# A transformer block with distance bias and routed experts on eight cores: values ahead of the first maxima, fillers in two more places, routing in three pieces

## The chip, the cores and the metric

The kernel runs on the eight cores of one Trainium2 chip. The same program runs on all of them with different data; no core waits for another. The metric is the time in device microseconds of the slowest core.

## The reference

A block of two halves, each added to its input, on x of 4 x 1024 tokens with 128 features:

```python
x = x + attention(layernorm(x))
x = x + experts(layernorm(x))

# attention: 16 heads of 8 features
scores = q @ k.T / sqrt(8)
scores = scores + bias[h, t - s]
out = softmax(scores) @ v
out = out @ w_out + b_out

# bias: rel = sign(t - s) * log1p(|t - s|); relu(rel * w1 + b1) @ w2 + b2

# experts: 8, hidden size 256, two per token
top, idx = top_k(x @ router_w.T, 2)
g = sigmoid(top); g = g / (sum(g) + 1e-10)
out += g_e * ((silu(x @ w_gate[e]) * (x @ w_up[e])) @ w_down[e])
```

Every expert is computed for every token; the weight g_e is zero where the expert was not chosen.

## The kernel before, in words

Each core takes 512 queries of one sequence of the batch with all 1024 keys of that sequence. All orders on the engines are written out by hand, with semaphores between them; each engine works strictly in the order of its program.

**Start.** TensorE runs IDLE = 13 fillers (`keep_busy`: each a product of the identity matrix with itself, its result unused; in fp32 each shows as two matmuls in the trace). Then it makes the distance bias: one matmul, the transpose of its partial maxima (`bmax_ps`), and a small matmul that spreads the maximum of each head (`btop_ps`). VectorE takes these maxima between its layer-norm statistics. SP stores the bias rows to HBM and loads from there, for each head, a table of 128 shifted rows (`load_tab`, into `tab`).

**Preparations.** x comes in three groups of 512 tokens: the first keys (0), the queries (1) and the second keys (2). For each group TensorE transposes the normalised x (`transpose_x`, L814), ScalarE copies it from PSUM (`copy_xt`), and TensorE projects it to K or Q (`project`, L820). The order is transpose 0, project 0, transpose 1, project 1, transpose 2, project 2. The values are projected apart (`project_values`, L827): those of the first keys behind project 2, those of the second keys behind the third maximum of head 0. VectorE adds their bias and writes them to `vall` (`values`, L597) at step VALUES_AT = 1 of the head loop. Each fp32 Q and K is split in three bf16 planes by ScalarE and VectorE (`first_k`, `first_rest`, `second`, `last_plane`). SP stores the planes to HBM and loads them rearranged, head by head, into `qst` and `kst`. For heads 0 and 1 TensorE picks the rows itself (`pick_rows`, L836).

**The maxima.** Each head has four `score_max` (L881: two matmuls of 512 columns, 72 rows), one for each 128 queries, into one of two pairs of PSUM banks. VectorE adds the table and takes the row maximum (`take_max`, L662). GpSimd splits the maxima in two bf16 parts (`split_maxima`), TensorE transposes these (`transpose_shift`, L928), and ScalarE copies them behind the rows of `qst` (`copy_shift`, L514), so that the later score matmuls subtract the maximum themselves.

**The head loop.** 128 steps g, eight per head u; step k covers 128 keys. A step is: `score_exp` (L899, one matmul of 512 columns, 98 rows) into one of two banks, the exponential on ScalarE (L537), the product with the exponential of the table (`etab`, made by ScalarE in two halves, `make_etab`, L510) on GpSimd or VectorE (L416, L688; `FIRST_BY` says which in head 0: MMMDDDMM, M for GpSimd and D for VectorE), and the product with the values (`values_product`, L920), six steps later. In a step called "P" (one per head from head 1 on) a second matmul (L903) adds the bias in PSUM and no product is needed. TensorE works in groups of four steps, and runs its maxima six ahead; VectorE takes them in the same order. After the last head come the projection of the outputs and the residual (`project_outputs`, L946), IDLE2 = 15 fillers, layer norm on VectorE and GpSimd, four transposes (L994) and IDLE3 = 1 filler.

**The experts.** For m in 0 to 15 (expert m // 2, hidden half m % 2) `gate_up(m)` runs six matmuls of 512 columns (L1020 to L1029) into one of two pairs of banks; ScalarE takes the sigmoid of the gate (L561), VectorE makes silu and the hidden half (L794, L798). `gate_up(m)` waits for the hidden half m - 2. `down` (L1040) follows three halves behind. The `router` (12 matmuls of eight columns, L1006 to L1008) stands between gate_up(0) and gate_up(1). VectorE's `route` (copy of the logits, four `max`, four `max_index`, a cast) follows the hidden half 0, and `choose` the hidden half 1. ScalarE takes the sigmoid of the two best logits behind the one of m = 0; GpSimd makes of them the weights `ge`. From m = 4 on VectorE adds one half of an expert's output (`add_expert`, L784) in each turn.

Three lines stand for the order on VectorE around the change:

```python
for a in range(QT, QT + AHEAD):
    take_max(a)
for g in range(STEPS + 1):
```

## Time and profile before

| | us |
|---|---|
| median of three timed runs | 223.26 |
| lowest and highest of them | 221.64, 223.51 |
| the profiled execution | 220.11 |
| its span on the slowest core (core 0) | 218.3 |
| spans of the eight cores | 218.3, 211.1, 211.0, 216.2, 217.5, 214.1, 213.4, 217.0 |
| TensorE busy on core 0 | 197.4 (90%) |
| VectorE, ScalarE, GpSimd busy on core 0 | 180.5, 130.1, 126.8 |

The span runs from the first to the last instruction of a core. What lies between span and time is the start and end of the execution. Busy times of TensorE are modelled, and matmuls overlap. The granted clock is the part of TensorE's full clock that was granted in a stretch: 1.00 is 2.4 GHz, 0.50 is 1.2 GHz.

### The profile page before, as it was taken

The page shows a single profiled execution, that of the slowest core. Times are in us where ns is not written, and L with a number is a line of the kernel's source. Part 1 is how long each engine was busy: PE and PEld are TensorE (multiplying, and loading weights), DVE is VectorE, ACT ScalarE, POOL GpSimd, SP SyncE. Part 2 cuts the span into 40 slices and gives each one's busy share as a digit, 9 for nine tenths or more (in the row PEclk, how much of TensorE's full clock was granted, in tenths as well). Part 3 has the DMA queues.
Part 4 walks back from the last instruction along what each step waited for, and adds up shares of the span by engine and source line. Part 5 has one row for each costly group of instructions (what it writes and reads, how often), then busy time and mean ns, then how long its engine had stood idle before and what let it go on. Part 6 is the DMA issues. An engine that isn't in the chain of part 4 may idle for free.

```text
span 218.3 us, 4879 instructions; the slowest of 8 cores (211.0 to 218.3 us)
## 1 busy us (share of the span) xinstructions
PE 197.4 (90%) x1762; PEld 115.9 (53%) x1762; DVE 180.5 (83%) x371; ACT 130.1 (60%) x239; POOL 126.8 (58%) x149
## 2 busy tenths in 40 slices
PE   6477987999999999999999999999789799999994
PEld 6243552234454444444435445345359588888893
DVE  6872768996899999999999999999785357778885
ACT  2114555758889788888988988988854122222320
POOL 8540402774997887798789779779624545300000
PEclk9955697559999999999999999999999757999999
DMA  5307336624299567697834644800000000000001
GB/s 151 109 18 223 132 134 168 214 70 164 85 255 276 150 226 293 191 185 269 241 103 156 202 138 116 228 21 0 3 3 0 0 0 0 3 0 2 0 3 48
DMA packets 9266, 24.98 MB, mean 114 GB/s; under 512 B 1146, under 2 KB 2730, under 8 KB 9242
## 3 DMA queue, kind: packets, MB, share of 16 engines
q1 hardware_dynamic: 9098, 24.44, 37.0%
q8 instruction: 14, 0.23, 0.5%
q10 hardware_dynamic: 144, 0.23, 0.4%
q14 instruction: 10, 0.08, 0.1%
HBM read 23.13 MB, written 1.54 MB: 113 GB/s over the span
## 4 chain that ended last, share of the span: by engine, by line
PE 71%; ACT 12%; issue 7%; DVE 6%; DMA 3%; POOL 1%; DVEq 0%; ACTq 0%
PE ps L899 14%; PE ps L920 13%; PE ps L881 9%; ACT prob L537 8%; PE ps L1040 6%; PE ps L903 6%; PE ps L1027 4%; PE ps L1029 4%; PE ps L1028 4%; PE ps L820 3%; DMA xk<-x_keys 3%; PE ps L836 2%; PE ps L814 1%; ACT tables L510 1%; PE ps L827 1%
## 5 line engine op out<-in xcount | busy, mean ns | idle before, releaser
L416 POOL TENSOR_TENSOR prob<-prob,tables 128x512 f32<-128x512 f32 x61 | 88.8, 1479 | 21.6 <-ACT prob L537 21.6
L662 DVE CUSTOM_DVE_ANT_0 ps<-ps,tables 128x1024 f32<-128x1024 f32 x64 | 77.8, 1238 | 8.7 <-PE ps L881 7.5
L537 ACT ACTIVATE prob<-ps 128x512 f32<-128x512 f32 x128 | 73.0, 600 | 19.8 <-PE ps L903 14.6
L899 PE MATMUL ps<-qst,kst 98*128 98x512 bf16 x128 | 51.1, 408 | 4.9 <-ACT prob L537 2.0
L688 DVE TENSOR_TENSOR prob<-prob,tables 128x512 f32<-128x512 f32 x53 | 48.0, 915 | 1.1 <-ACT prob L537 1.1
L881 PE MATMUL ps<-kst,qst 72*128 72x512 bf16 x128 | 40.7, 403 | 1.7 <-DVE row_max L662 1.0
L920 PE MATMUL ps<-prob,vall 128*32 128x128 f32 x1024 | 35.0, 278 | 0.0
L920 PEld LDWEIGHTS ps<-prob,vall 128*32 128x32 f32 x1024 | 26.2, 110 | 15.4 <-issue 8.8
L899 PEld LDWEIGHTS ps<-qst,kst 98*128 98x128 bf16 x128 | 12.3, 98 | 36.5 <-ACT prob L537 24.1
L561 ACT ACTIVATE prob<-ps 128x512 f32<-128x512 f32 x16 | 9.6, 597 | 27.9 <-PE ps L1029 25.1
L510 ACT ACTIVATE tables<-tables 128x704 f32<-128x704 f32 x32 | 24.9, 782 | 0.0
L794 DVE TENSOR_TENSOR prob<-ps,prob 128x512 f32<-128x512 f32 x16 | 11.1, 692 | 10.0 <-ACT prob L561 9.9
L881 PEld LDWEIGHTS ps<-kst,qst 72*128 72x128 bf16 x128 | 12.6, 102 | 11.7 <-issue 3.6
L1040 PEld LDWEIGHTS ps<-w_raw,tables 128*128 128x128 f32 x128 | 16.4, 191 | 1.8 <-DVE tables L798 0.6
L1040 PE MATMUL ps<-w_raw,tables 128*128 128x128 f32 x128 | 16.6, 276 | 0.4 <-DVE tables L798 0.4
L903 PE MATMUL ps<-rest,ident 128*128 128x512 f32 x28 | 15.0, 618 | 0.0
L405 POOL CAST shifts<-row_max 128x4 bf16<-128x4 f32 x16 | 8.7, 546 | 10.3 <-DVE row_max L662 9.9
L1027 PE MATMUL ps<-yt_high,w_high 128*128 128x512 f32 x30 | 14.0, 466 | 0.0
L1029 PE MATMUL ps<-yt_high,w_low 128*128 128x512 f32 x30 | 12.8, 427 | 0.0
L1028 PE MATMUL ps<-yt_low,w_high 128*128 128x512 f32 x30 | 12.7, 424 | 0.0
L426 POOL TENSOR_TENSOR w_low<-w_raw,w_high 128x256 fp32r<-128x256 f32 x16 | 11.2, 732 | 2.5 <-DVE yt_low L750 2.5
L798 DVE TENSOR_TENSOR tables<-ps,prob 128x512 f32<-128x512 f32 x16 | 11.1, 692 | 1.2
(133 smaller groups left out, 209.0 us busy)
## 6 DMA issues: line engine op xcount, KB each, us to landing
tables<-bias_rows SPq DMA_DIRECT2D x16, 704.0 KB, 6.3
rest<-bias_rows SPq DMA_DIRECT2D x14, 256.0 KB, 5.9
kst<-k_planes SPq DMA_DIRECT2D x14, 144.0 KB
w_raw<-w_gate SPq DMA_DIRECT2D x2, 512.0 KB, 6.9
w_raw<-w_up SPq DMA_DIRECT2D x2, 512.0 KB, 6.7
w_raw<-w_down SPq DMA_DIRECT2D x2, 512.0 KB, 7.2
qst<-q_planes SPq DMA_DIRECT2D x42, 24.0 KB
k_planes<-kp SPq DMA_DIRECT2D x1, 768.0 KB, 3.5
```

Source lines behind the costliest of these rows:

```text
L416: pool.tensor_tensor(prob[g % PROBS][:, :], prob[g % PROBS][:, :], etab[u % ETABS][:, k * P:k * P + QUERIES], ALU.mult).then_inc(pool_mult ...
L510: nc.scalar.activation(etab[h % ETABS][:, cols], tab[h % 2][:, cols], ACT.Exp).then_inc(etab_made, 1)
L537: nc.scalar.activation(prob[g % PROBS][:, :], exp_ps[turn_of(g) % 2], ACT.Exp).then_inc(exp_done, 1)
L662: nc.vector.tensor_tensor_reduce(out=max_ps[a % 2], in0=max_ps[a % 2], in1=tab[u % 2][:, q * P:q * P + SEQ], scale=1.0, scalar=-3.0e38, op ...
L688: nc.vector.tensor_tensor(prob[g % PROBS][:, :], prob[g % PROBS][:, :], etab[u % ETABS][:, k * P:k * P + QUERIES], ALU.mult)\
L881: last = nc.tensor.matmul(max_ps[a % 2][:, c * 512:(c + 1) * 512], qst[u % 4][0:ROWS, q * P:(q + 1) * P], kst[u % 4][0:ROWS, c * 512:(c + ...
L899: last = nc.tensor.matmul(exp_ps[turn_of(g) % 2], kst[u % 4][0:KROWS, k * P:(k + 1) * P], qst[u % 4][0:KROWS, :], start=True, stop=by(g) ! ...
L903: last = nc.tensor.matmul(exp_ps[turn_of(g) % 2], ident[:, :], chunk_bias[u % 2][:, :], start=False, stop=True)
L920: last = nc.tensor.matmul(ot_ps[u % 2][VW * j:VW * j + VW, :], vall[:, k, u, :], prob[g % PROBS][:, j * P:(j + 1) * P], start=k == 0, stop ...
L1027: nc.tensor.matmul(gu_ps[c][i], w_high[i][:, cols], yt_high[:, :], start=True, stop=False)
L1029: last = nc.tensor.matmul(gu_ps[c][i], w_low[i][:, cols], yt_high[:, :], start=False, stop=True)
L1040: last = nc.tensor.matmul(down_ps[(2 * e + part) % 4][:, q % 2 * P:(q % 2 + 1) * P], hidden[e % HB][c][:, q * P:(q + 1) * P], w_raw[2][:, ...
```

## The change

The projection of both value groups stands behind project 2 and ahead of the picks, and VectorE adds the value bias to both ahead of the first `take_max`; the wait for them (`v_ready`) stands ahead of the first `transpose_shift`. transpose_x(2) stands ahead of project(1). IDLE goes from 13 to 11; three fillers are added behind the transpose of the bias maxima, three behind the spread of the head maxima, one behind transpose_x(0). Four fillers and two more stand ahead of the maxima 4 and 5, the first behind a wait for the picked rows of head 1. In head 0 two fillers follow the maxima of each of the steps 3 to 7, into a part of bank 7 that is not in use. Both halves of etab 1 are made ahead of `copy_shift(0)`. IDLE2 goes from 15 to 20 and IDLE3 from 1 to 2. The router stands behind gate_up(1); `route` becomes `take_logits` (m = 1) and `index_experts` (m = 2), and `choose` moves to m = 3; ScalarE's sigmoid of the best logits moves behind that of m = 2. The first addition of an expert's output moves from m = 4 to m = 5, which has two.

```diff
@@ -34,7 +34,6 @@
 MAX_STEPS = HEADS * QT
 STEPS = HEADS * KC
 AHEAD = 2
-VALUES_AT = 1
 PHASE = 0
 LEAD = 6
 LAG = 6
@@ -45,7 +44,8 @@
 OT_COPY_AT, NORM_AT, SHIFT_AT = 0, 2, 6
 PROBS = 13
 ETABS = 3
-IDLE, IDLE2, IDLE3 = 13, 15, 1
+IDLE, IDLE2, IDLE3, IDLE_MAX = 11, 20, 2, 4
+IDLE_AT = range(3, 8)
 GROUP = 4
 EXP_AT, EXP_COLS = (7, 3), TABW // 2
 WEIGHTS_AT, WEIGHTS_FROM = 4, 6
@@ -55,6 +55,8 @@
 RQ = 4
 REL_W = NREL // RQ
 DOWN_BEHIND = 3
+FIRST_ADD = 5
+ADD_BEHIND = 4
 HB = 3
 
 
@@ -95,6 +97,12 @@
 def turn_of(g):
 
     return g + 1 + min(HEADS - 1, (g - SHIFT_AT - 1) // KC + 1)
+
+
+def adds_at(m):
+
+    due = m - ADD_BEHIND
+    return [] if m < FIRST_ADD else list(range(due + 1)) if m == FIRST_ADD else [due]
 
 
 def shift_turn(h):
@@ -205,6 +213,7 @@
         o_t_ps, proj_ps = ps[0:DM - DH, 0, :], ps[:, 1, :]
         tail_ps = [ps[:, 2 + i, 0:2 * (DM + 1)].rearrange("p (q c) -> p q c", q=2) for i in range(2)]
         idle2_ps = ps[:, 4, 0:P]
+        idle_loop_ps = ps[:, 7, 2 * P:3 * P]
         yt_ps, logits_ps = [ps[:, 6 + i, 0:QUERIES // 2] for i in range(2)], ps[:, 5, 0:QT * EXPERTS]
         gu_ps = [(ps[:, 2 * c, :], ps[:, 2 * c + 1, :]) for c in range(2)]
         down_ps = [ps[:, 4 + i, 0:QUERIES // 2] for i in range(4)]
@@ -526,8 +535,9 @@
                     nc.scalar.copy(kst[1][0:SHIFT_AT_ROW, i * 512:(i + 1) * 512], next_k_ps[i]).then_inc(picked, 1)
                 for part in range(2):
                     make_etab(0, part)
+                make_etab(1, 0)
+                make_etab(1, 1)
                 copy_shift(0)
-                make_etab(1, 0)
                 for g in range(STEPS + OT_COPY_AT + 1):
                     u, k = g // KC, g % KC
                     if g < STEPS:
@@ -541,7 +551,7 @@
                         copy_ot(u - 2)
                     if k == EXP_AT[0] and u + 2 < HEADS:
                         make_etab(u + 2, 0)
-                    if k == EXP_AT[1] and u + 1 < HEADS:
+                    if k == EXP_AT[1] and 1 <= u < HEADS - 1:
                         make_etab(u + 1, 1)
                     if k == WEIGHTS_AT and 0 <= u - WEIGHTS_FROM < 2 * W_PIECES:
                         copy_weights(u - WEIGHTS_FROM)
@@ -559,7 +569,7 @@
                     if m >= 2:
                         act.wait_ge(silu_ready, m - 1)
                     nc.scalar.activation(sg[m % 2][:, :], gu_ps[m % 2][0], ACT.Sigmoid).then_inc(sg_ready, 1)
-                    if m == 0:
+                    if m == 2:
                         act.wait_ge(top_ready, 1)
                         nc.scalar.activation(sig[:, :, :], top[:, :, 0:2], ACT.Sigmoid).then_inc(sig_ready, 1)
 
@@ -650,6 +660,10 @@
 
                 dve.wait_ge(picked_in_ps, 2)
                 nc.vector.tensor_copy(kst[0][0:SHIFT_AT_ROW, 0:512], pick_k_ps[0]).then_inc(picked, 1)
+                dve.wait_ge(v_cleared, 2)
+                dve.wait_ge(rows_loaded, 16)
+                values(0)
+                values(1)
 
                 def take_max(a):
 
@@ -702,12 +716,6 @@
                           .then_inc(residual_ready, 1)
                     for a in max_steps_at(g):
                         take_max(a)
-                    if g == VALUES_AT:
-                        dve.wait_ge(v_cleared, 2)
-                        dve.wait_ge(rows_loaded, 16)
-                        values(0)
-                        values(1)
-
                     inverted = [u - 2] if k == NORM_AT and u >= 2 else []
                     for h in inverted:
                         invert_sum(h)
@@ -749,7 +757,7 @@
                     half = slice(i * 256, (i + 1) * 256)
                     nc.vector.tensor_tensor(yt_low[:, half], yt_ps[i], yt_high[:, half], ALU.subtract).then_inc(yt_low_ready, 1)
 
-                def route():
+                def take_logits():
 
                     dve.wait_ge(logits_in_ps, 1)
                     nc.vector.tensor_copy(logits[:, :, :], logits_ps.rearrange("p (q e) -> p q e", q=QT)).then_inc(gate_chain, 1)
@@ -757,6 +765,9 @@
                     for q in range(QT):
                         last = nc.vector.max(top[:, q, :], logits[:, q, :])
                     last.then_inc(top_ready, 1)
+
+                def index_experts():
+
                     dve.wait_ge(top_ready, 1)
                     for q in range(QT):
                         last = nc.vector.max_index(top_at[:, q, :], top[:, q, :], logits[:, q, :])
@@ -785,7 +796,7 @@
                             y[:, q, :], down_ps[(2 * e + part) % 4][:, q % 2 * P:(q % 2 + 1) * P], ge[:, q, e:e + 1],
                             y[:, q, :], ALU.mult, ALU.add).then_inc(added, 1)
 
-                for m in range(2 * EXPERTS + DOWN_BEHIND + 1):
+                for m in range(2 * EXPERTS + ADD_BEHIND):
                     e, c = m // 2, m % 2
                     if m < 2 * EXPERTS:
                         dve.wait_ge(sg_ready, m + 1)
@@ -797,12 +808,14 @@
                         dve.wait_ge(silu_ready, m + 1)
                         nc.vector.tensor_tensor(hidden[e % HB][c], gu_ps[c][1], silu[c][:, :], ALU.mult)\
                           .then_inc(hidden_ready, 1)
-                    if m == 0:
-                        route()
                     if m == 1:
+                        take_logits()
+                    if m == 2:
+                        index_experts()
+                    if m == 3:
                         choose()
-                    if m >= DOWN_BEHIND + 1:
-                        add_expert((m - DOWN_BEHIND - 1) // 2, (m - DOWN_BEHIND - 1) % 2)
+                    for i in adds_at(m):
+                        add_expert(i // 2, i % 2)
 
             @block.tensor
             def _(pe):
@@ -848,20 +861,24 @@
                   .then_inc(bias_in_ps, 1)
                 pe.wait_ge(bias_chain, 1)
                 nc.tensor.transpose(bmax_ps, bmax[:, :], ident[0:HEADS * RQ, 0:HEADS * RQ]).then_inc(bmax_in_ps, 1)
+                keep_busy(3, idle_ps)
                 pe.wait_ge(head_max_ready, 1)
                 nc.tensor.matmul(btop_ps, head_max[:, :, :].rearrange("a h j -> a (h j)"), one[:, :], start=True, stop=True)\
                   .then_inc(btop_in_ps, 1)
+                keep_busy(3, idle_ps)
                 transpose_x(0)
+                keep_busy(1, idle_ps)
                 pe.wait_ge(small_loaded, 16)
                 project(0)
                 transpose_x(1)
+                transpose_x(2)
                 project(1)
-                transpose_x(2)
                 project(2)
 
                 pe.wait_ge(xt_ready, 3)
                 pe.wait_ge(pick_ready, 2 * PLANES)
                 project_values(0)
+                project_values(1)
                 pick_rows(0, pick_q_ps, QS, plane_ready[QS])
                 pick_rows(0, pick_k_ps[0], KEYS[0], plane_ready[KEYS[0]])
                 pick_rows(0, pick_k_ps[1], KEYS[1], plane_ready[KEYS[1]])
@@ -912,8 +929,6 @@
                         pe.wait_ge(exp_done, g + 1)
                     else:
                         pe.wait_ge(dve_multiplied, done_before("D", g + 1))
-                    if g == 0:
-                        pe.wait_ge(v_ready, 2)
                     if k == 0 and u >= 2:
                         pe.wait_ge(norm_done, u - 1)
                     for j in range(QT):
@@ -959,9 +974,12 @@
                     if a == 2:
                         pe.wait_ge(picked, 4)
                         pick_rows(1, next_k_ps[1], KEYS[1], plane_ready[KEYS[1]])
-                        project_values(1)
-                for a in range(QT, QT + AHEAD):
-                    score_max(a)
+                pe.wait_ge(picked, 6)
+                keep_busy(IDLE_MAX, idle_ps)
+                score_max(QT)
+                keep_busy(IDLE_MAX // 2, idle_ps)
+                score_max(QT + 1)
+                pe.wait_ge(v_ready, 2)
                 transpose_shift(0)
                 for base in range(0, STEPS + GROUP, GROUP):
                     for g in range(base, base + GROUP):
@@ -970,6 +988,8 @@
                             score_exp(g)
                         for a in max_steps_at(g):
                             score_max(a)
+                        if g in IDLE_AT:
+                            keep_busy(2, idle_loop_ps)
                         if k == SHIFT_AT and u + 1 < HEADS:
                             transpose_shift(u + 1)
                         if k == NORM_AT and u >= 2:
@@ -1045,7 +1065,7 @@
                 for m in range(2 * EXPERTS + DOWN_BEHIND):
                     if m < 2 * EXPERTS:
                         gate_up(m)
-                    if m == 0:
+                    if m == 1:
                         router()
                     if m >= DOWN_BEHIND:
                         down((m - DOWN_BEHIND) // 2, (m - DOWN_BEHIND) % 2)
```

## Rows read from the trace of the kernel before

**Rows 1.** Spans of three of the eight cores and their mean granted clock, slowest core first.

```profile
core 0: 218.3 us, clock 0.914
core 1: 211.1 us, clock 0.958
...
core 7: 217.0 us, clock 0.945
```

**Rows 2.** Shares of the chain of waits by engine (the page, core 0).

```profile
PE 71%; ACT 12%; issue 7%; DVE 6%; DMA 3%; POOL 1%; DVEq 0%; ACTq 0%
```

**Rows 3.** Windows of core 0: stretch, length, busy us (instructions) per engine, clock, DMA.

```profile
8.00:12.00 4.00, 0.82 (x5) 0.26 (x3) 3.90 (x24) 0.00 (x0) 3.64 (x6) 0.97 0.03 10
...
20.00:26.00 6.00, 5.33 (x17) 3.23 (x16) 3.57 (x5) 3.55 (x7) 2.50 (x7) 0.55 0.33 137
...
33.00:36.00 3.00, 1.38 (x9) 0.51 (x9) 3.00 (x5) 1.29 (x3) 0.40 (x2) 0.94 0.61 93
36.00:46.00 10.00, 9.74 (x40) 3.12 (x39) 8.99 (x15) 7.31 (x13) 6.87 (x8) 0.50 0.53 188
```

**Rows 4.** The same windows of core 1.

```profile
12.00:16.00 4.00, 2.90 (x6) 1.39 (x6) 2.54 (x9) 1.61 (x3) 0.64 (x3) 0.57 0.38 94
...
36.00:46.00 10.00, 10.00 (x45) 3.47 (x47) 8.89 (x14) 5.71 (x11) 7.89 (x10) 0.50 0.43 132
```

**Rows 5.** Windows of core 0, from gate_up(0) to the end.

```profile
171.93:218.30 46.37, 43.17 (x236) 37.61 (x236) 32.51 (x81) 9.77 (x17) 9.51 (x17) 0.89 0.02 7
```

**Rows 6.** Windows of core 1, from gate_up(0) to the end.

```profile
168.43:211.10 42.67, 38.61 (x236) 33.76 (x236) 32.22 (x81) 9.70 (x17) 9.54 (x17) 0.99 0.02 7
```

**Rows 7.** Timeline of core 0: the exponentials behind two bias matmuls.

```profile
49.68 0.60 ACT L537 ACTIVATE prob<-ps 128x512 f32<-128x512 f32 x1 [2.13 <-PE ps L903]
...
57.31 0.60 ACT L537 ACTIVATE prob<-ps 128x512 f32<-128x512 f32 x1 [0.96 <-PE ps L903]
```

**Rows 8.** Timeline of core 7: VectorE's latest table.

```profile
91.48 1.23 DVE L662 CUSTOM_DVE_ANT_0 ps<-ps,tables 128x1024 f32<-128x1024 f32 x1 [3.41 <-DMA tables<-bias_rows]
```

**Rows 9.** Timeline of core 0: start, us, engine, line, operation, xcount, idle before.

```profile
12.01 1.12 PE L814 MATMUL ps<-ident,xn 128*128 128x128 f32 x4 [0.71 <-DVE xn L590]
...
22.94 1.91 PE L827 MATMUL ps<-w_all,xt 128*128 128x128 f32 x8
...
27.86 1.02 PE L881 MATMUL ps<-kst,qst 72*128 72x512 bf16 x4 [0.72 <-issue]
...
28.61 1.23 DVE L662 CUSTOM_DVE_ANT_0 ps<-ps,tables 128x1024 f32<-128x1024 f32 x1 [1.39 <-PE ps L881]
...
32.62 1.23 DVE L662 CUSTOM_DVE_ANT_0 ps<-ps,tables 128x1024 f32<-128x1024 f32 x1 [0.36 <-PE ps L881]
...
35.54 0.79 ACT L510 ACTIVATE tables<-tables 128x704 f32<-128x704 f32 x1
...
36.35 0.60 ACT L537 ACTIVATE prob<-ps 128x512 f32<-128x512 f32 x1
...
39.44 1.28 DVE L597 TENSOR_TENSOR vall<-ps,rows 128x512 f32<-128x512 f32 x2
```

**Rows 10.** Timeline of core 1, preparations.

```profile
11.07 0.66 PE L814 MATMUL ps<-ident,xn 128*128 128x128 f32 x4 [0.71 <-DVE xn L590]
...
18.30 1.12 PE L820 MATMUL ps<-xt,w_all 128*128 128x512 f32 x2 [0.68 <-ACT xt L467]
...
24.41 1.02 PE L881 MATMUL ps<-kst,qst 72*128 72x512 bf16 x4 [0.72 <-issue]
```

**Rows 11.** Timeline of core 0, between the attention and the feed-forward part.

```profile
165.80 3.51 PE L842 MATMUL ps<-ident 128*128 128x128 f32 x30
...
170.37 1.10 PE L994 MATMUL ps<-ident,xn 128*128 128x128 f32 x4 [1.05 <-DVE xn L744]
```

**Rows 12.** Timeline of core 1, gate_up(3).

```profile
174.96 0.50 PE L1027 MATMUL ps<-yt_high,w_high 128*128 128x512 f32 x1 [0.77 <-DVE tables L798]
```

**Rows 13.** Windows of core 7.

```profile
20.00:26.00 6.00, 4.36 (x19) 2.29 (x19) 3.94 (x5) 4.06 (x8) 2.50 (x7) 0.99 0.71 222
```

## The prediction

> **What bounds the kernel now.** I read first the spans of the eight cores [rows 1]: the time is that of the slowest core, and the cores differ by 7.3 us while they run the same program. Behind the span stand 1.8 us: the profiled execution took 220.11 us with a span of 218.3. The three timed runs have a median of 223.26, 3.15 us over the profiled one. I make the sum on the profiled execution and add the 3.15 at the end.
>
> The chain of waits is 71% TensorE, 12% ScalarE and 6% VectorE [rows 2]. TensorE ends most steps, so its clock matters. The stretches of core 0 [rows 3] show where it was granted 1.2 GHz instead of 2.4: from about 12 to 25 us (preparations) and from 36 to 49 us (head 0). Before the first fall TensorE had been busy 0.82 of 4 us, before the second 1.38 of 3 us. Core 1 [rows 4] had the first low stretch only in 12 to 16, but the second as long as core 0's. The blocks of the feed-forward part take 46.37 us on core 0 at a mean clock of 0.89 [rows 5] and 42.67 on core 1 at 0.99 [rows 6]: the third low stretch costs 3.7 us where it comes. It came on cores 0, 3, 4 and 5, not on 1, 2, 6 and 7, by the windows of each core. From head 1 on the pace is even: ScalarE's exponential behind a bias matmul came at 49.68 and again at 57.31, 7.63 us per head [rows 7], and nothing in the change touches that.
>
> Core 7 is third slowest although it had no third low stretch. There VectorE waited 3.41 us for one late table load [rows 8]. That wait is chance and stays; so core 7 may be the one that ends last afterwards.
>
> **The change part by part.** All on core 0 first.
>
> *Fillers and order in the preparations.* From the first transposes (12.01) to the first score matmul (27.86) core 0 needs 15.85 us [rows 9], core 1, with 10 us less of the low clock, 13.34 (11.07 to 24.41) [rows 10]: 2.5 us for 10 us of low clock, 0.25 us per us. Seven fillers are added around the row where TensorE was busy 0.82 of 4. One filler is two matmuls; 30 of these took 3.51 us [rows 11], so 0.23 us each and 1.6 us in all. Six of them lie in waits for VectorE (the bias maximum and its head maxima), and the last in the 0.77 us before project(0). They cost nothing while the clock is full, and push the transposes by some 0.6 us where it is low. If they keep the clock, core 0 wins the 2.5 and core 1's own 3.3 us of low clock at 0.25, 0.9 more: 3.4 us. If they do not, nothing. I take 3.4, since they more than double TensorE's work in the stretch that preceded the fall. The start loses two fillers (13 to 11); 0.5 us less work early is the doubt in this.
>
> *transpose_x(2) ahead of project(1).* On core 1 project(2) started at 18.30 behind a 0.68 us wait for xt [rows 10]; now the copy of xt(2) runs beside project(1). Project(2) comes up to 1.2 us sooner, but ScalarE and VectorE then have the casts and rests of Q and the second keys in series, so less arrives. Bounds 0 and 1.3; I take 0.7.
>
> *Values ahead of the maxima.* TensorE gets the second eight value matmuls before pick_rows: 1.91 us at the low clock [rows 9], about 1.0 at the full one. At the full clock the picks wait for the planes anyway (this is its cover: VectorE's four steps for the last two planes), at the low clock up to 1.7 us show. VectorE's two additions of 0.64 us (at 39.44) [rows 9] leave head 0 and go where it idled 1.39 us before the first maximum: 1.28 in 1.39, nothing. The stall of 0.36 before the fourth maximum, which the value matmuls caused, goes: -0.36. The wait for v_ready moves to ahead of the first shift transpose and score products queue behind it; it is met with the second addition, ahead of the first maximum, so nothing waits. SP's plane stores and head loads come earlier with the planes; its first two table loads do not move, and core 1's first maximum, 3.4 us before core 0's, did not wait for its table, so a first maximum at about 24 should find it too (if not: the wait is the price).
>
> *etab(1) both halves before the shift copy.* The 0.79 us at 35.54 [rows 9] no longer stands between the shift copy and the first exponential; the score matmul now ends it, so -0.4. The other half leaves step 3 of head 0. Six fillers (1.4 us) stand ahead of score_max(4) and (5), where TensorE waited for maxima: bounds 0 and +0.9, I take 0.
>
> *Fillers in head 0.* From its first exponential (36.35) to the eleventh step behind it (49.68) core 0 needs 13.3 us [rows 7, 9]; at the steady pace eleven steps are 10.5. So 2.8 us is all that a full clock could give, with the values' 1.28 in it. Ten fillers cost 2.3 us of TensorE at the full clock, beside a VectorE that has four maxima of 1.23 us [rows 9] and three products (7 us). At the low clock a value matmul takes 0.21, a filler 0.43, ten 4.3 us, and TensorE was busy 9.74 of 10 us there [rows 3]: they would be paid, +4.3 less the values' 1.28, so +3.0. They start at step 3 only, while the fall came at the first exponential. Between -2.8 and +3.0 I take -1.4: that the stretch gets shorter, not that it goes.
>
> *Router behind gate_up(1), routing in three pieces.* On core 1 TensorE idled 0.77 us before gate_up(3), waiting for a hidden half that VectorE made behind the whole of route() [rows 12]. The same instructions remain; the 12 router matmuls now fall where TensorE waits for hidden(0). -0.77 at the full clock, nothing at the low one (TensorE never idles there). The first two additions fall into m = 5 together, 1.2 us of VectorE, with down(2) not yet waiting: 0. If ge came late, down(2) would wait; bound +0.7.
>
> *15 to 20 fillers and 1 to 2 in the tail.* Twenty take 4.68 from 165.80 and end at 170.48, against the first transpose at 170.37 [rows 11]: +0.1, and no more because the fourth yn comes later. They fill the idle microsecond before the fall at 172: -3.7 on core 0.
>
> **Sum.** Core 0: 218.3 - 3.4 - 0.7 - 0.36 - 0.4 - 1.4 - 0.77 + 0.1 - 3.7 = 207.7. Core 7: its first low stretch ended by 20 us (clock 0.99 from there, where core 0 had 0.55 [rows 3, 13]), so 7 us at 0.25 are 1.8 instead of 3.4, and no third stretch: 217.0 - 1.8 - 0.7 - 0.36 - 0.4 - 1.4 - 0.77 + 0.1 = 211.7. The slowest counts: 211.7 + 1.8 = 213.5 for a profiled execution, and + 3.15 = 216.6 us.
>
> The Trainium skill, "TensorE: Matmul & The Clock Gate", Part 1, has a rule that speaks against all fillers: once three cores of a die run dense matmuls, a current limiter takes the whole die to 13/16 of the clock. The rows do not bear it out: eight cores run the feed-forward part together and core 1 has 0.99 over 42.67 us [rows 6]. By that rule every stretch that TensorE ends would cost up to 23% more; by the rows nothing.
>
> **Rivals.**
> 1. *Both low stretches go.* For it: the fillers stand where TensorE was least busy. Against: in head 0 they start behind the fall. Another 1.4 us on core 7, and if no core meets a late table load, the end is core 0's 207.7 - 1.4: 206.3 to 210.3 of span, 211 to 215 us. Chance 0.22.
> 2. *It does not do what it says*: the clock falls in the preparations all the same, because the waits for VectorE before and after the bias maximum remain, and head 0 stays low with its fillers half paid. Then only -0.7 - 0.36 - 0.4 - 0.77 and about 1 paid back or won: 220 to 222. Chance 0.22.
> 3. *Slower: head 0's fillers at the low clock.* Place: steps 3 to 7; price +3.0; it decides if the clock is still down from step 3 to 7 and comes back no sooner than before. With the preparations kept low, where the value matmuls cost 1.7, fillers 0.6 and the order gives back 1.5: +0.8, and - 0.36 - 0.4 - 0.77: +2.3, 225.5. Against it: on core 1 the clock came back within 4 us in the preparations [rows 4], so a low stretch need not last as it did in head 0. Chance 0.08.
> 4. *All cores get less clock because all work denser.* From the rows: 0.10 of mean clock in the feed-forward part was worth 3.7 us [rows 5, 6], so 0.2 less on every core would be +7.4 there and, with TensorE at 71% of the chain, half as much again in the heads; with the other terms won (-6.6) about +4: 227. Chance 0.02. It is the skill's rule above.
>
> **How the numbers follow.** The forecast has 0.46. Its own range is 214 to 219 (head 0 between 0 and -2.8, the order between 0 and 1.3). With rival 1 and most of rival 2 the range is 210.5 to 222. A measurement of this kernel tells about 1% from no change, so the bound is at 221.0: forecast, rival 1 and a little over half of rival 2 lie below it, 0.80; the rest of rival 2 is within 1%, 0.11; rivals 3 and 4, less what stays within, 0.09.
>
> **What would show it.** Clock: 1.00 from 12 to 25 us on most cores (step one), and in head 0 a low stretch shorter than the 13.5 us of all cores before. First score matmul at about 23.5 on core 0 (27.86 less 3.4, 0.7), the first exponential at about 31.5. VectorE: values between the kst cast and the first maximum with idle below 0.2 us, no stall before the fourth maximum. Feed-forward: no 0.77 us wait before gate_up(3), length 41.9 us on every core. Wrong would be: a clock of 0.5 in 12 to 25 on the slowest core; fillers in steps 3 to 7 with 0.43 us each; a first maximum that waits for its table; a slowest core whose loss lies in the steady heads.

## The result, and the profile after

The changed kernel took 225.31 us (median of 20 runs, 224.06 to 226.46), the kernel before 223.17 (20 runs, 217.99 to 236.78). The ratio is 1.026, with a 95% interval of 1.020 to 1.031: slower, where I had forecast 216.6 us and a range of 210.5 to 222. (The ratio is above that of the two medians, 1.010, because the comparison leaves disturbed runs out, the 231 to 237 us ones of before among them.)

The spans of the cores, with their mean granted clock, are the first thing to read:

```profile
core 0: 224.1 us, clock 0.861
core 1: 220.9 us, clock 0.864
core 2: 208.9 us, clock 0.992
core 3: 204.4 us, clock 1.000
core 4: 205.9 us, clock 1.000
core 5: 207.8 us, clock 0.992
core 6: 220.7 us, clock 0.863
core 7: 221.9 us, clock 0.865
```

Before, all eight stood between 211 and 218.3 [rows 1]. Now there are two kinds of core. Four are 9 to 14 us shorter than the slowest core before (218.3), at a clock of 0.99 to 1.00. Four are longer, at 0.86, and they are two pairs of neighbours, 0/1 and 6/7. The chain of waits of core 0 and the clock row of its page (tenths of full clock, 40 slices):

```profile
PEclk9999887788888888888888888888888899999999
PE 79%; ACT 8%; issue 5%; DVE 4%; DMA 2%; DVEq 0%; ACTq 0%
```

TensorE has 79% of the chain, before 71% [rows 2]; from the fifth slice to the 32nd the row shows 8, but for two slices with 7, where 0.50 stood from 38 to 41 us. The windows of core 0 (stretch, length, busy us and instructions of PE, PEld, DVE, ACT and POOL, clock, DMA share, GB/s):

```profile
12.00:19.00 7.00, 6.15 (x33) 3.88 (x31) 4.89 (x12) 4.54 (x8) 3.33 (x10) 1.00 0.50 96
21.00:36.00 15.00, 11.88 (x54) 6.01 (x52) 11.88 (x19) 8.60 (x15) 3.92 (x5) 0.81 0.64 168
43.00:150.00 107.00, 106.26 (x1053) 49.27 (x1053) 93.13 (x155) 84.61 (x155) 76.13 (x74) 0.81 0.54 171
182.00:204.00 22.00, 21.93 (x130) 19.02 (x130) 16.97 (x46) 6.36 (x13) 9.54 (x17) 1.00 0.00 1
```

The same of core 3, which kept the full clock, and its feed-forward part:

```profile
12.00:19.00 7.00, 6.18 (x32) 4.00 (x32) 4.86 (x13) 4.50 (x9) 3.12 (x10) 1.00 0.65 179
21.00:36.00 15.00, 13.38 (x79) 7.99 (x77) 13.29 (x22) 10.35 (x18) 5.47 (x8) 1.00 0.61 183
43.00:150.00 107.00, 102.13 (x1204) 48.66 (x1203) 102.21 (x177) 91.21 (x173) 89.47 (x80) 1.00 0.59 167
162.65:204.40 41.75, 38.55 (x236) 33.91 (x236) 32.08 (x81) 9.66 (x17) 9.55 (x17) 1.00 0.02 7
```

Up to 19 us the two cores are alike, at the full clock. Then core 0 has 0.81, a level that no window of before in my prediction had, and keeps it through the heads: in the 107 us from 43 on it gets 1053 matmuls done and core 3 1204, 13% fewer. From about 180 us its clock is 1.00 again. By windows of 0.2 us the fall is at 19.7, 19.9, 20.4 and 20.2 us on cores 0, 1, 6 and 7, and the return at 180.2, 180.5, 180.2 and 180.0. That is where the feed-forward part begins: its first matmul stands at 182.39, 178.96, 178.79 and 180.12 us on these cores. Core 0 runs it at 1.00 in 41.7 us, as core 3 does, so its loss lies ahead of it, in the heads above all. A head has become slower with it. The exponentials behind bias matmuls of core 3, then of core 0:

```profile
40.39 0.60 ACT L547 ACTIVATE prob<-ps 128x512 f32<-128x512 f32 x1 [1.49 <-PE ps L920]
48.02 0.60 ACT L547 ACTIVATE prob<-ps 128x512 f32<-128x512 f32 x1 [0.96 <-PE ps L920]
55.66 0.60 ACT L547 ACTIVATE prob<-ps 128x512 f32<-128x512 f32 x1 [0.97 <-PE ps L920]
```

```profile
46.33 0.60 ACT L547 ACTIVATE prob<-ps 128x512 f32<-128x512 f32 x1 [1.09 <-PE ps L920]
54.95 0.60 ACT L547 ACTIVATE prob<-ps 128x512 f32<-128x512 f32 x1 [1.22 <-PE ps L920]
```

7.64 us per head on core 3, as before [rows 7], and 8.62 on core 0. Over the first thirteen such heads core 3 needs 101.7 us (40.39 to 142.09) and core 0 113.7 (46.33 to 160.01): 12.0 us. VectorE feels it too: core 0 waits 17.5 us in its maxima for score matmuls, where it waited 7.5 before (first its wait of before, then its two waits of after):

```profile
DVE ps L662 <- PE ps L881: 7.5, 15, 2.0
```

```profile
DVE ps L676 <- PE ps L898: 17.5, 18, 1.7
DVE ps L676 <- DMA tables<-bias_rows: 3.2, 1, 3.2
```

It was not this execution alone. In each of the 20 executions of the changed kernel at least one pair of neighbours had a mean clock of about 0.864, 48 of 80 pairs. The median span of those 96 cores is 221.55 us, that of the other 64 cores 206.65, and none of these is over 211.2. So the price is 14.9 us on a core, and as the slowest core counts, one pair is enough. That the changed kernel would have been the faster one without it is inferred here from the 64 other cores; on four other chips it was measured (below).

Behind these rows the Trainium skill, "TensorE: Matmul & The Clock Gate", Part 1, has the peak-current limiter at 13/16 of the clock when at least three cores of a die run dense matmuls. The level agrees (0.81). The place does not in this trace: it held pairs, not a whole die, and ended as the densest part of the kernel began. The traces of the first group below are nearer to it, with 0.81 on all four cores of a die inside that part.

### The profile page after: what moved, and what is told of

Read it like the earlier page. It is cut to its first block, busy times and chain, and to the rows that moved or that the text cites. A ratio compares the mean times of both kernels' runs of the same rounds, so it can differ in the third digit from the quotient of the medians.

```text
span 224.1 us, 4987 instructions; the slowest of 8 cores (204.4 to 224.1 us)
## 1 busy us (share of the span) xinstructions
PE 210.2 (94%) x1816; PEld 125.7 (56%) x1816; DVE 180.4 (81%) x371; ACT 132.3 (59%) x239; POOL 120.5 (54%) x149
## 4 chain that ended last, share of the span: by engine, by line
PE 79%; ACT 8%; issue 5%; DVE 4%; DMA 2%; DVEq 0%; ACTq 0%
PE ps L935 17%; PE ps L916 16%; PE ps L898 11%; PE ps L920 7%; PE ps L1060 6%; ACT prob L547 5%; PE ps L855 5%; PE ps L1047 3%; PE ps L1049 3%; PE ps L1048 3%; DMA xk<-x_keys 2%; PE ps L849 2%; PE ps L943 1%; ACT w_high L507 1%; DVE stats L590 1%
## 5 line engine op out<-in xcount | busy, mean ns | idle before, releaser
L425 POOL TENSOR_TENSOR prob<-prob,tables 128x512 f32<-128x512 f32 x61 | 82.0, 1354 | 41.6 <-ACT prob L547 41.2
L676 DVE CUSTOM_DVE_ANT_0 ps<-ps,tables 128x1024 f32<-128x1024 f32 x64 | 77.7, 1235 | 20.8 <-PE ps L898 17.5
L916 PE MATMUL ps<-qst,kst 98*128 98x512 bf16 x128 | 52.7, 438 | 2.8 <-ACT prob L547 1.5
L702 DVE TENSOR_TENSOR prob<-prob,tables 128x512 f32<-128x512 f32 x53 | 49.4, 940 | 2.9 <-ACT prob L547 2.9
L898 PE MATMUL ps<-kst,qst 72*128 72x512 bf16 x128 | 44.9, 440 | 2.7 <-issue 2.7
L935 PEld LDWEIGHTS ps<-prob,vall 128*32 128x32 f32 x1024 | 30.5, 121 | 17.6 <-POOL prob L425 13.0
L935 PE MATMUL ps<-prob,vall 128*32 128x128 f32 x1024 | 40.4, 307 | 0.0
L855 PE MATMUL ps<-ident 128*128 128x128 f32 x112 | 19.5, 334 | 2.2 <-POOL identb L376 2.1
L898 PEld LDWEIGHTS ps<-kst,qst 72*128 72x128 bf16 x128 | 13.3, 105 | 13.6 <-issue 13.3
L855 PEld LDWEIGHTS ps<-ident 128*128 128x128 f32 x112 | 18.4, 243 | 3.8 <-POOL identb L376 2.1
L920 PE MATMUL ps<-rest,ident 128*128 128x512 f32 x28 | 17.1, 698 | 0.0
L1047 PE MATMUL ps<-yt_high,w_high 128*128 128x512 f32 x30 | 12.9, 430 | 0.0
```

Source lines behind the costliest of these rows:

```text
L425: pool.tensor_tensor(prob[g % PROBS][:, :], prob[g % PROBS][:, :], etab[u % ETABS][:, k * P:k * P + QUERIES], ALU.mult).then_inc(pool_mult ...
L676: nc.vector.tensor_tensor_reduce(out=max_ps[a % 2], in0=max_ps[a % 2], in1=tab[u % 2][:, q * P:q * P + SEQ], scale=1.0, scalar=-3.0e38, op ...
L702: nc.vector.tensor_tensor(prob[g % PROBS][:, :], prob[g % PROBS][:, :], etab[u % ETABS][:, k * P:k * P + QUERIES], ALU.mult)\
L855: nc.tensor.matmul(bank, ident[:, :], ident[:, :], start=True, stop=True)
L898: last = nc.tensor.matmul(max_ps[a % 2][:, c * 512:(c + 1) * 512], qst[u % 4][0:ROWS, q * P:(q + 1) * P], kst[u % 4][0:ROWS, c * 512:(c + ...
L916: last = nc.tensor.matmul(exp_ps[turn_of(g) % 2], kst[u % 4][0:KROWS, k * P:(k + 1) * P], qst[u % 4][0:KROWS, :], start=True, stop=by(g) ! ...
```

## The experiments

"With 0.81" below means an execution in which at least one pair of cores has a mean clock under 0.9, so one in which the level lasted; a short stretch of it does not count. Each group ran on one chip, beside its own runs of the kernel before; they were five chips. The theories: P, dense preparations at the full clock bring 0.81; H, the fillers in head 0 do; C, it is a matter of the chip or the moment; L, of how a program is loaded; R, each execution draws anew.

### First group: parts taken out

**Without the seven fillers of the preparations.**

```diff
-IDLE, IDLE2, IDLE3, IDLE_MAX = 11, 20, 2, 4
+IDLE, IDLE2, IDLE3, IDLE_MAX = 13, 20, 2, 4
...
-                keep_busy(3, idle_ps)
...
-                keep_busy(3, idle_ps)
...
-                keep_busy(1, idle_ps)
```

> The changed kernel without the seven fillers of the preparations and with 13 at the start; all else as changed. Theory P (both cores of a pair of neighbours go dense at the full clock in the preparations, and this brings the granted clock of 0.81 from about 20 to 180 us): the clock falls to 0.50 at about 12 us on most cores as before the change, few pairs come to 0.81, and the time is 212 to 220 us. Theory H (the fillers and the denser order of head 0 bring or hold the 0.81): the 0.81 stays on most pairs, 224 to 226 us.

**With the values in their old places.**

```diff
-                values(0)
-                values(1)
...
+                    if g == 1:
...
+                        values(0)
+                        values(1)
...
-                project_values(1)
...
+                        project_values(1)
...
                         if g in IDLE_AT:
+                            pe.wait_ge(v_ready, 2)
                             keep_busy(2, idle_loop_ps)
```

> The changed kernel with the second eight value matmuls back behind the third maximum and both value additions back at step 1 of head 0 (the fillers of head 0 wait for them); the fillers stay. Theory P in its narrow form (the unbroken run of projections and sixteen value matmuls from 15 to 18.6 us is what counts): fewer pairs at 0.81, the others at about 205 us, time 208 to 222. Theory P in its wide form (a full clock through the preparations on both cores of a pair is enough): 0.81 as often as in the changed kernel, 224 to 226. Theory H: also 224 to 226.

**Without the fillers at head 0.**

```diff
-                keep_busy(IDLE_MAX, idle_ps)
...
-                keep_busy(IDLE_MAX // 2, idle_ps)
...
-                        if g in IDLE_AT:
-                            keep_busy(2, idle_loop_ps)
```

> The changed kernel without the six fillers ahead of maxima 4 and 5 and the ten in head 0. Theory P: 0.81 from about 20 us on as often as in the changed kernel, 223 to 226 us; on cores without it the clock falls to 0.50 in head 0 as before. Theory H: no pair at 0.81, 208 to 214 us.

**Before, with only the tail and the routing changed.**

```diff
-IDLE, IDLE2, IDLE3 = 13, 15, 1
+IDLE, IDLE2, IDLE3 = 13, 20, 2
...
-                    if m == 0:
+                    if m == 1:
                         router()
...
```

The routing on VectorE and ScalarE and the additions of the experts' outputs are those of the changed kernel too.

> The kernel before with only the routing in three pieces behind later halves and the 20 and 2 fillers of the tail. Theory P and H alike: no more 0.81 than in the kernel before; the feed-forward part 41.9 us on every core (42.67 less 0.77), no third low stretch, so 0.8 to 4 us less than before: 217 to 222 us.

Measured, beside a before of 223.61 us: 214.92, 218.22, 216.81 and 221.13; ratios 0.972 [0.955, 0.988], 0.984 [0.968, 1.001], 0.978 [0.963, 0.994] and 0.995 [0.987, 1.003]. None of their 23 executions had 0.81, and one of 13 of before had (230.68). Every part that I took out seemed to cure it, which is to say that no part was shown to be its cause: the changed kernel itself was missing beside them. The tail and the routing alone can't be told from no change.

The level itself was there, though. All four traces of this group have 5 to 15 us of 0.81 between 180 and 197 us, inside the feed-forward part. The four cores of die 0 have it in all four; cores 6 and 7 have it too in the two kernels with fillers left out. In the kernel with only the tail and routing changed it lay from 186 to 193 us on cores 0 and 1; the same 2 us of core 0, then of core 4:

```profile
187.00:189.00 2.00, 2.00 (x13) 1.82 (x13) 1.60 (x4) 0.60 (x1) 0.00 (x0) 0.81 0.00 0
```

```profile
187.00:189.00 2.00, 2.00 (x14) 1.82 (x13) 1.90 (x7) 0.60 (x1) 1.52 (x3) 1.00 0.00 0
```

Its feed-forward part took 42.8 us on core 0 and 41.8 on core 4, where I had expected 41.9 on every core. The low stretch of 0.50 at the start of that part, which four cores had before, is on none of its eight.

### Second group: the changed kernel beside them, on another chip

The changed kernel unaltered, that without the fillers at head 0 (edit as above), that without either group of fillers, and that without the ten fillers in head 0's steps:

```diff
-                        if g in IDLE_AT:
-                            keep_busy(2, idle_loop_ps)
```

> The changed kernel unaltered, as the control of the others of this call. If the 0.81 belongs to the program (theory P or H), at least two cores have a mean clock of about 0.86 and 221 us in every execution, 224 to 226 us in all. If it belongs to the chip or the moment (theory C), the four kernels of this call are alike in it, and the changed kernel can show none: then 206 to 211 us.

> The changed kernel without the six fillers ahead of maxima 4 and 5 and the ten in head 0, once more, since 0.81 begins at 20 us in the changed kernel, ahead of these fillers, and still was missing without them. Theory C: as often at 0.81 as the changed kernel beside it. Theory H2 (what the cores do from 24 us on matters, also for the fall at 20 us on a neighbour, whose clock of the trace need not start at the same moment): no core at 0.81 again, 215 to 218 us.

> The changed kernel with neither the fillers of the preparations nor those of head 0 (13 at the start); values, transposes, tables, routing and tail as changed. All theories: no 0.81 caused by the program; the clock falls to 0.50 in the preparations and in head 0 as before. The order alone: -0.7 -0.36 -0.4 -0.8 and the tail, 217 to 220 us. If it is below 215, the order is worth more than the fillers.

> The changed kernel without the ten fillers in steps 3 to 7 of head 0 alone; the seven of the preparations and the six ahead of maxima 4 and 5 stay. Theory C: as the changed kernel beside it. Theory P: 0.81 as in the changed kernel, 223 to 226. Theory H in its narrow form (the ten fillers decide): none at 0.81, 211 to 217 us.

Measured: before 221.84; changed 213.44 (0.969 [0.957, 0.981]); no head fillers 215.87 (0.970 [0.957, 0.983]); without both 226.86; no fillers in the steps 214.73 (0.975 [0.960, 0.991]). The unaltered kernel was faster here, though some 2 us over what I had expected of it without 0.81, and none of its four executions had 0.81. The one without any of these fillers had it in three of four (228.14, 227.64, 226.07; the fourth 219.93), where I had expected it in none. So on this chip it was fillers left out that went with 0.81, the opposite of P and H. The windows of that fourth execution show what the fillers are for (core 2, where the low clock of before is back in both places, 0.52 and 0.50):

```profile
12.00:18.00 6.00, 5.23 (x16) 3.23 (x15) 3.29 (x10) 2.42 (x5) 1.34 (x6) 0.52 0.49 104
...
32.00:46.00 14.00, 13.72 (x46) 4.53 (x46) 11.34 (x18) 7.50 (x13) 10.55 (x10) 0.50 0.75 167
```

And head 0 from 32 to 40 us on core 2, without the head's fillers and then in the changed kernel beside it:

```profile
32.00:40.00 8.00, 7.74 (x35) 2.59 (x34) 6.58 (x10) 5.22 (x9) 5.85 (x7) 0.50 0.60 164
```

```profile
32.00:40.00 8.00, 5.59 (x50) 3.71 (x48) 4.59 (x7) 4.24 (x8) 5.33 (x6) 1.00 0.84 204
```

### Third group: the same again, on a third chip

> The changed kernel unaltered on another chip, control of this call. Theory C (a chip or a moment decides whether pairs of cores fall to 0.81; the program only makes it more or less likely): either none at 0.81 and 212 to 215 us, or at least one pair in most executions and 224 to 226 us; nothing between.

> The kernel of e1 (no fillers in the preparations). If the changed kernel beside it shows 0.81: theory P says clearly fewer executions with it here (at most 1 of 4), theory C as many. If it shows none: none here either, 213 to 216 us.

> The kernel of e3 (no fillers ahead of maxima 4 and 5 and in head 0). If the changed kernel beside it shows 0.81: theory P and C say as often here, theory H2 says none. If it shows none: none here, 214 to 218 us, 2 us over the changed kernel.

> The kernel of e2 (second values and both additions where they were). If the changed kernel beside it shows 0.81: the narrow form of theory P (the unbroken run of projections and sixteen value matmuls) says at most 1 of 4 executions with it, theory C as many. If it shows none: 217 to 220 us, 4 us over the changed kernel, the price of the values in head 0 and after the third maximum.

Measured: before 222.52; changed 214.19 (0.961 [0.943, 0.979]), one of its four executions with 0.81 (225.2, cores 0 and 1); without the preparations' fillers 225.85, all five executions with 0.81; no head fillers 218.18 (0.980 [0.966, 0.993]); old values 218.60 (0.983 [0.965, 1.001]). C alone, that the program does not matter, falls: on one chip, within minutes, one kernel had it in 5 of 5 and the three others in 1 of 12. The spans without the preparations' fillers show pairs again, one on each die:

```profile
core 0: 222.0 us, clock 0.858
core 1: 223.1 us, clock 0.851
core 2: 210.5 us, clock 0.976
core 3: 213.6 us, clock 0.968
core 4: 207.4 us, clock 0.984
core 5: 207.4 us, clock 0.984
core 6: 222.4 us, clock 0.858
core 7: 222.1 us, clock 0.857
```

### Fourth group: denser on purpose, on a fourth chip

Three times the value matmuls, at the full clock, in the place where 0.81 begins; and the values put between and behind the picks:

```diff
-                    for q in range(4):
+                    for q in 3 * list(range(4)):
```

```diff
-                project_values(0)
-                project_values(1)
                 pick_rows(...)
+                project_values(0)
                 ...
+                project_values(1)
```

> The changed kernel with each of the sixteen value matmul pairs issued three times into the same place (the result is the same): 3.6 us more of unbroken fp32 work at about 17 us, some 3.5 us longer preparations. Theory P (this dense work on both cores of a pair brings 0.81): more pairs at 0.81 than in the changed kernel beside it, in nearly every execution, 226 to 230 us. Theory C (the program's density does not matter, the chip or the load of the program does): as many as beside it; if none, 216 to 219 us.

> The changed kernel with project_values(0) between the pick of Q and that of the first keys, and project_values(1) behind the last pick, where TensorE waits 0.7 us for the copy; the same instructions. Theory P: no pair at 0.81 even if the changed kernel has it, 211 to 215 us. Theory C: as the changed kernel beside it.

> The changed kernel unaltered, control of this call: either none at 0.81 and 212 to 215 us, or a pair at 0.81 in most executions and 224 to 226.

Measured: before 223.56, two of nine executions with 0.81 (236.73 and 235.34, the whole of die 1); thrice 215.66 (0.976 [0.967, 0.984]); spread 214.61 (0.969 [0.958, 0.980]); changed 212.44 (0.962 [0.950, 0.975]); no execution of the three with 0.81. The value matmuls of the thrice kernel and of the changed one beside it (core 2, both), 5.52 us unbroken for 1.95:

```profile
16.91 5.52 PE L840 MATMUL ps<-w_all,xt 128*128 128x128 f32 x48
25.09 1.02 PE L898 MATMUL ps<-kst,qst 72*128 72x512 bf16 x4 [0.72 <-issue]
```

```profile
16.83 1.95 PE L840 MATMUL ps<-w_all,xt 128*128 128x128 f32 x16
22.17 1.02 PE L898 MATMUL ps<-kst,qst 72*128 72x512 bf16 x4 [0.72 <-issue]
```

TensorE was busy at the full clock for the whole of 16 to 24 us on seven of eight cores there, with a first score matmul 2.9 us later, and nothing fell. So density in this place is not enough to bring 0.81, and P in that form falls. The changed kernel beside it had none either, so whether density adds to the chance where 0.81 is frequent was not tried. The spread values gained nothing over the changed order.

### Fifth group: two loads of one kernel, on a fifth chip

The kernel without the preparations' fillers, loaded twice, beside the changed kernel.

> The kernel of e1 (no fillers in the preparations), loaded once. Theory L (what decides is fixed when a program is loaded): 0.81 in nearly all or in nearly none of its executions, 225 or 215 us, independently of the second label. Theory C (chip and program decide): the same as the second label. Theory R (each execution draws anew): a mixture, near the 5 of 9 that this kernel had so far.

> The same kernel under a second label on the same chip. Theory L: all or none, and it may differ from the first label; theory C: the same share as the first; theory R: a mixture again.

> The changed kernel unaltered on this chip. Theory L and R: 0.81 or not independently of the two others; theory C with a chip that brings it: 0.81 here if it is there in e1. Without it 212 to 215 us, with it 224 to 226.

Measured: before 221.84; first load 225.17, four of six executions with 0.81; second load 224.41, four of six; changed 211.46 (0.962 [0.939, 0.985]), none of four. Both loads are mixed in the same proportion, so L falls, and R stands: on this chip each execution draws anew, with a chance that depends on the program. Windows of core 6 in the first load, and of core 3 in the same execution:

```profile
12.00:16.00 4.00, 3.23 (x10) 1.72 (x9) 2.33 (x9) 1.05 (x2) 1.15 (x5) 0.50 0.22 57
18.00:21.00 3.00, 3.00 (x20) 2.25 (x19) 2.01 (x3) 2.08 (x4) 2.53 (x7) 1.00 1.02 178
24.00:90.00 66.00, 64.55 (x574) 32.34 (x574) 56.54 (x95) 48.22 (x86) 42.37 (x43) 0.81 0.68 175
```

```profile
24.00:90.00 66.00, 60.51 (x620) 29.95 (x620) 59.59 (x103) 51.26 (x95) 45.97 (x45) 1.00 0.68 190
```

Here the clock rose from 0.50 to 1.00 at 17.2 us and fell to 0.81 at 21.9. That order was seen where the fillers are missing; in the profiled execution of the changed kernel no 0.50 went ahead of the fall on cores 0, 1, 6 and 7 (1.00 from 12 to 19 us), so it is no condition.

**Over all groups.** On the chips of the second, third and fifth group, kernels with the new order but without the preparations' fillers had 0.81 in 16 of 21 executions, those with these fillers in 1 of 28, before in none of 21. On these three chips the difference is shown. It is no rule for every chip: in the first group it was 0 of 4 without them and 0 of 8 with them, and in the comparison the changed kernel, which has them, had 0.81 in 20 of 20. What makes the fall is not shown.

## Why the prediction was wrong

**The step that failed** is the weighing of rival 4, in the prediction's words: "The rows do not bear it out: eight cores run the feed-forward part together and core 1 has 0.99 over 42.67 us." From it came a chance of 0.02, and a sum in which the heads keep their pace ("7.63 us per head [rows 7], and nothing in the change touches that"). The row was right and the inference was not. That the densest stretch runs at 1.00 in one trace says nothing of what begins at 20 us: in the profile after, core 0 has 0.81 through the heads, 8.62 us per head, and 1.00 from 180 us, where TensorE is busy 21.93 of 22 us. Nor does it speak for other executions: the first group's traces have 0.81 in that very part. I had looked for the limiter where the work is densest and took its absence there for absence. I had also looked at one profiled execution, with 1.8 us around its span, while the question was what share of executions would meet it. Rival 4 was mis-drawn too: it spoke of "all cores" and of the feed-forward part; it came on some pairs, and in the heads. Its 227 us was near the 225.31 by luck: it put 7.4 us on the feed-forward part and half of that on the heads, and core 0 lost 12.0 us in thirteen heads and nothing in the feed-forward part (41.7 us at 1.00). The last of its signs of being wrong, a slowest core whose loss lies in the steady heads, is the one that came.

The other terms, on the cores with the full clock:

- *Preparations* (forecast -3.4 and -0.7). From the first transposes (12.03) to the first score matmul (22.97) core 2 needs 10.94 us, core 0 before 15.85 [rows 9]: -4.9, the two terms together (-4.1) somewhat small. The clock is 1.00 throughout, also on core 0 up to 19 us. The first low stretch is gone on seven of eight cores; core 5 has 0.50 from 12 to 15 us.
- *Values* (forecast: hidden). On core 3 VectorE makes both at 21.28 and idles 0.19 before its first maximum, where it had idled 1.39:

```profile
21.28 1.27 DVE L607 TENSOR_TENSOR vall<-ps,rows 128x512 f32<-128x512 f32 x2
...
22.00 1.02 PE L898 MATMUL ps<-kst,qst 72*128 72x512 bf16 x4 [0.72 <-issue]
...
22.74 1.23 DVE L676 CUSTOM_DVE_ANT_0 ps<-ps,tables 128x1024 f32<-128x1024 f32 x1 [0.19 <-PE ps L898]
...
29.95 1.25 ACT L547 ACTIVATE prob<-ps 128x512 f32<-128x512 f32 x2 [0.48 <-PE ps L916]
...
31.48 0.61 PE L855 MATMUL ps<-ident 128*128 128x128 f32 x4
```

- *First exponential* (forecast -0.36 and -0.4). It comes 7.95 us behind the first score matmul (22.00 to 29.95), before 8.49: -0.54. Smaller: from the end of the fourth maximum to the shift copy core 3 needs 1.45 us (27.44 to 28.89), core 0 before 1.16 (33.77 to 34.93). TensorE's fillers ahead of score_max(4) and (5) lie there; that they are the reason was not tried apart.
- *Head 0* (forecast -1.4, between -2.8 and +3.0). From the first exponential to the eleventh step, 29.95 to 40.39, 10.44 us, before 13.3: -2.9, the whole of what a full clock could give. The low stretch is gone on six of eight cores (cores 0 and 2 have 0.50 for some 3 us from 38 and from 36 us); two fillers take 0.45 us on core 3 (31.48 to the next matmul at 31.93), the price of the full clock. On core 0, at 0.81 and 0.50, the same eleven steps took 14.6 us (31.74 to 46.33). Where the clock is full this is rival 1's mechanism, and I gave it 0.22. It was the term that I undersized, for the reason that the fillers start behind the fall; on core 3 the fall did not come. Beside the changed kernel, leaving the head's fillers out cost 2.4 us (215.87 against 213.44) and 4.9 on the third chip (218.18 against the changed kernel's executions without 0.81, median 213.27).
- *Order of the values.* The old places beside it cost 218.60 against 213.27, 5.3 us: more than the terms -0.36 and the values' share of head 0. Not all of it is the order: in that version the head's fillers wait for the values, and its trace has 0.50 in head 0 again on all eight cores, for 3 to 7 us; the changed kernel's beside it has it on two.
- *Feed-forward part* (forecast 41.9 us). 41.75 on core 3, no low stretch, no wait before gate_up(3). The 0.77 us of [rows 12] are gone (the end of the router, the start of gate_up(2), that of gate_up(3)):

```profile
166.66 0.25 PE L1028 MATMUL ps<-wr_high,yt_low 128*128 128x8 f32 x1
...
166.77 0.48 PE L1047 MATMUL ps<-yt_high,w_high 128*128 128x512 f32 x1
...
168.24 0.39 PE L1047 MATMUL ps<-yt_high,w_high 128*128 128x512 f32 x1
```

- *Tail* (forecast -3.7 on core 0). No core has the low stretch of 0.50 at the start of the feed-forward part, which four had before. In this kernel it is not measured apart; the kernel with only tail and routing changed gave 221.13 against 223.61 us, 0.995 [0.987, 1.003], too little to tell.

So on the cores with the full clock the savings came, that of the first exponential smaller than forecast and most others larger, and where 0.81 stays away they show: on four other chips the changed kernel took 213.44, 214.19, 212.44 and 211.46 us against 221.84, 222.52, 223.56 and 221.84, all ratios between 0.961 and 0.969, with intervals that end at 0.985 or lower. In the comparison the loss of 14.9 us on some pair of cores in every execution outweighed them.

**What stays open.** The changed kernel had 0.81 in 20 of 20 executions of the comparison and in 1 of 16 on the four other chips. None of the theories explains that. P, H and L were tried on chips where this kernel rarely has it, so what they say holds there. That some chips, or moments, put this kernel on the wrong side is the reading that is left, and it was argued, not tried; which chip or chips the comparison ran on is not on record. The cores of a fallen pair ended their values within about 1 us of each other in the traces, but at least ten pairs as close did not fall. No version that ran beat the changed kernel where 0.81 stays away, and none was tried where it always comes.

## What to carry to other kernels

A clock that is full in one stretch is no evidence for another stretch, and one trace is none for another execution. Before filling idle time on all cores, ask of every level that the records can show when it starts and ends, and give the case in which one pair of cores loses it a real chance, as the slowest core alone counts. When a large change is measured slower, look first whether the time went on all cores or on some, and at which clock; here the cores split 206.65 to 221.55. An ablation says nothing until the unaltered kernel has run beside it on the same chip, in enough executions, and on more than one chip: here the same kernel had the level in 1 of 16 and in 20 of 20.

## What the hardware showed that I had not expected

- A granted clock of 0.81 on pairs of neighbouring cores (0/1, 2/3, 4/5, 6/7), the other pair of the same die at 0.99 to 1.00. In the profiled execution it began at 19.7 to 20.4 us and ended at 180.0 to 180.5, within 1.5 us of the start of the feed-forward part on cores 1, 6 and 7 and 2.2 us ahead of it on core 0. Over the 20 executions it cost 14.9 us of 206.65. In before it took a whole die in two executions of the fourth group (236.73 and 235.34).
- In the profiled execution the feed-forward part, TensorE busy 38.55 of 41.75 us on core 3, ran at 1.00 behind 180.5 us on every core. In the kernel without head fillers (first group) 0.81 lay inside it on six cores, all four of die 0 and 6 and 7, and ended while TensorE stayed busy. Core 0:

```profile
182.00:189.00 7.00, 7.00 (x41) 6.33 (x40) 5.52 (x14) 1.79 (x3) 1.47 (x3) 0.84 0.00 0
190.00:194.00 4.00, 4.00 (x28) 3.56 (x27) 3.20 (x8) 1.19 (x2) 0.00 (x0) 1.00 0.01 2
```

- On three chips kernels with the seven fillers (1.6 us of TensorE) in waits of the preparations had 0.81 in 1 of 28 executions, those without them in 16 of 21. More work on TensorE went with the lower level being rarer there; in the comparison it did not keep it away.
